# Sums of squares by transposes, and other orders of work in the first and the last chunk

### What does this kernel compute?

```python
xn = layernorm(x)
# branch 1
a  = causal_dwconv(rmsnorm(xn, g0)) + xn        # depthwise, 3 taps, then 256x256
h  = min_gru(rmsnorm(a, g1))                    # a first-order recurrence along the tokens
b  = h + a
s  = gelu(rmsnorm(b, g2) @ w1.T + b1) @ w2.T + b2 + b   # 1024 hidden
# branch 2, all operands in blocks of 16 rounded to FP4 values
q  = fp4_quant_dequant
f  = q(silu(q(xn) @ q(w_gate).T) * (q(xn) @ q(w_up).T)) @ q(w_down).T   # 704 hidden
out = x + s * silu(f)

def rmsnorm(x, gamma):
    n = jnp.sqrt(jnp.sum(x * x, axis=-1, keepdims=True))
    return x / jnp.maximum(n, 1e-12) * x.shape[-1] ** 0.5 * (gamma + 1.0)
```

### Which lines change?

- `sum_squares`: four transposes of the squares into a whole bank, in place of four products with a column of ones; `clamp_sums` first reduces the bank along its free axis.
- The remainders of branch 2's weights: TensorE writes the transposed weights again, adds the rounded part times minus the identity onto them, and ScalarE copies the result. Before, VectorE subtracted.
- The first chunk has another order on VectorE, ScalarE and TensorE.
- The last chunk has a `tail` of its own on the three engines: down products ahead of the second products of branch 1, and each tile's outputs as they come.
- GpSimd's sum of output and residual, in all chunks that it does but the last, also waits for five remainders of the activations (`actlo_ready`).
- GpSimd's low weights in the first chunk wait for VectorE's `xslo_ready`.

```diff
@@ GpSimd
             def output_sum(c):
                 pool.wait_ge(sg_ready, T * (c + 1))
+                if c < B - 2:
+                    pool.wait_ge(actlo_ready, KF * (c + 1) + 5)
                 pool.wait_ge(xres_ready, 16 * (c + 1))
                 nc.gpsimd.tensor_tensor(o[:], o[:], x_res[:], ALU.add).then_inc(out_ready, 1)
...
@@ VectorE
                 dve.wait_ge(ss_done, n + 1)
-                V.tensor_scalar(ss_row[:], bank[:, 0:T], 1.0 / D, NORM_FLOOR_SQ / D, ALU.mult,
+                s = steps.mark(V.tensor_reduce(ss_sum[:], bank.rearrange("p (t f) -> p t f", f=P), AX.X, ALU.add))
...
-            def down_weight_low(e):
-
-                dve.wait_ge(dnhi_ready, e + 1)
-                cut = slice(e * P, (e + 1) * P)
-                V.tensor_tensor(dn_lo[:, :, cut], hqt_ps, dn_hi[:, :, cut].bitcast(F32),
-                                ALU.subtract).then_inc(dnlo_ready, 1)
...
+            def tail(c):
+                ratios = fp4_ratios(hid[:, 1, :], NBI, hidden_scales(c, 1))
+                hidden_values(c, 1, fp4_round(NBI, ratios))
+                ratios = fp4_ratios(hid[:, 2, :], NBI, hidden_scales(c, 2))
+                hidden_low(c, 0)
+                rounded = fp4_round(NBI, ratios)
+                gelus_low(c, range(KF // 2))
+                hidden_values(c, 2, rounded)
+                gelus_low(c, range(KF // 2, KF))
+                hidden_low(c, 1)
...
@@ ScalarE
+            def weight_low(p):
+
+                act.wait_ge(wqm_done, p + 1)
+                for lo, src in weight_places(p, gu_lo):
+                    last = A.copy(lo, src)
+                last.then_inc(wqlo_ready, 1)
...
+            def tail(c):
                 hq_columns(c, 0)
-                if front:
-                    front_xq(c + 1)
-                gelus_high(c, range(KF // 2, KF))
-                silu_f(c, 0, w_ps[:, 2 if front else 0, :])
+                for j in range(KF // 2, KF):
+                    gelus(c, (j,))
+                    gelus_high(c, (j,))
+                for t in range(1, T):
+                    hq_columns(c, t)
+                    silu_f(c, t - 1, w_ps[:, (t - 1) % 2, :])
+                silu_f(c, T - 1, w_ps[:, (T - 1) % 2, :])
...
@@ TensorE
                 for t in range(T):
-                    last = M.matmul(bank[:, t:t + 1], sqs[:, t * P:(t + 1) * P], ones[:, 0:1],
-                                    start=True, stop=True)
+                    last = M.transpose(bank[:, t * P:(t + 1) * P], sqs[:, t * P:(t + 1) * P], ident[:])
                 last.then_inc(ss_done, 1)
...
+            def weight_rest(p):
+
+                pe.wait_ge(wqhi_ready, p + 1)
+                weight_columns(p, False)
+                places = weight_places(p, gu_hi)
+                for i, (hi, bank) in enumerate(places):
+                    last = M.matmul(bank, minus_ident[:], hi, start=False, stop=i == len(places) - 1)
+                last.then_inc(wqm_done, 1)
...
+            def tail(c):
+                hq_transposes(c, 0, (sg_ready, T * c))
+                ff1(c, range(KF // 2, KF))
+                for t in range(T):
+                    if t >= 2:
+                        pe.wait_ge(g_ready, T * c + t - 1)
+                    down(c, t, w_ps[:, t % 2, :])
+                    if t < T - 1:
+                        hq_transposes(c, t + 1, (hqtlo_ready, T * c + t + 1))
+                    ff2(c, t, gu_ps[:, t // 2, t % 2, :], None)
```

More of the change, by code:

```diff
@@ L93, in mixed_recurrent_kernel @@
         ident = sb("ident", [P, P])
-        ones = sb("ones", [P, P])
+        minus_ident = sb("minus_ident", [P, P], F32R)
         neg_half = sb("neg_half", [P, T])
@@ L129, in mixed_recurrent_kernel @@
         x1 = sb("x1", [P, KD, L])
+        ss_sum = sb("ss_sum", [P, T])
         ss_row = sb("ss_row", [P, T])
@@ L187, in mixed_recurrent_kernel @@
         wqhi_ready = sem("wqhi_ready")
+        minus_ready = sem("minus_ready")
+        wqm_done = sem("wqm_done")
+        dnm_done = sem("dnm_done")
         wqlo_ready = sem("wqlo_ready")
@@ L323, in _ @@
             steps = Steps(pool_step)
-            nc.gpsimd.memset(ones[:], 1.0)
             constants = steps.mark(nc.gpsimd.memset(neg_half[:], -0.5))
@@ L364, in first @@
                 rms_scale(0)
+                pool.wait_ge(xslo_ready, KD)
                 low_weights(1)
                 rms_scale(1)
+                pool.wait_ge(xslo_ready, 2 * KD)
+                low_weights(2)
                 layernorm_scales(1, 3)
-                low_weights(2)
             def body(c, front):
@@ L521, in clamp_sums @@
                 dve.wait_ge(ss_done, n + 1)
-                V.tensor_scalar(ss_row[:], bank[:, 0:T], 1.0 / D, NORM_FLOOR_SQ / D, ALU.mult,
+                s = steps.mark(V.tensor_reduce(ss_sum[:], bank.rearrange("p (t f) -> p t f", f=P), AX.X, ALU.add))
+                dve.wait_ge(dve_step, s)
+                V.tensor_scalar(ss_row[:], ss_sum[:], 1.0 / D, NORM_FLOOR_SQ / D, ALU.mult,
                                 ALU.max).then_inc(ss_ready, 1)
@@ L550, in recurrence @@
                 V.tensor_tensor(x1[:, k, :], take[:, k, :], x1[:, k, :], ALU.add).then_inc(x2_ready, 1)
[L552 to L556, removed]
             def output(c, t, bank):
@@ L585, in weight_scales, with weight_ratios, weight_values @@
                 return fp4_scales(rows, tiles * NBD)
-            def weight_values(p, scales):
+            def weight_ratios(p, scales):
                 rows, tiles = weight_rows(p)
-                rounded = fp4_round(tiles * NBD, fp4_ratios(rows, tiles * NBD, scales))
+                return fp4_ratios(rows, tiles * NBD, scales)
+            def weight_values(p, ratios):
+                _, tiles = weight_rows(p)
+                rounded = fp4_round(tiles * NBD, ratios)
                 if p >= 2:
-                    dve.wait_ge(wqt_done, p - 1)
+                    dve.wait_ge(wqm_done, p - 1)
                 fp4_values(hq[:, p % 2, 0:tiles * D], tiles * NBD, rounded).then_inc(wq_ready, 1)
@@ L599, in down_weight @@
                     dve.wait_ge(ld_dn, 16)
-                dve.wait_ge(wqt_done, NFULL + e)
+                dve.wait_ge(wqm_done, NFULL + e)
                 quantise(dn_rows[:, e, :], hq[:, e, 0:NI], NBI).then_inc(wq_ready, 1)
-            def down_weight_low(e):
-                dve.wait_ge(dnhi_ready, e + 1)
-                cut = slice(e * P, (e + 1) * P)
-                V.tensor_tensor(dn_lo[:, :, cut], hqt_ps, dn_hi[:, :, cut].bitcast(F32),
-                                ALU.subtract).then_inc(dnlo_ready, 1)
             carried = {}
@@ L616, in first @@
                 front_taps(0)
-                weight_values(0, weight_scales(0))
-                front_fp4_low(0)
[L619 to L623, removed]
+                weight_values(0, weight_ratios(0, weight_scales(0)))
+                ratios = weight_ratios(1, weight_scales(1))
+                add_squares(0)
+                weight_values(1, ratios)
+                clamp_sums(0, w_ps[:, 0, :])
+                front_fp4_low(0)
+                ratios = weight_ratios(2, weight_scales(2))
                 scaled(0, x1, w_ps[:, 1, :], (x1_ready, KD))
-                weight_low(1)
+                weight_values(2, ratios)
                 scaled_low(0)
-                weight_values(2, weight_scales(2))
-                weight_values(3, weight_scales(3))
-                weight_low(2)
+                weight_values(3, weight_ratios(3, weight_scales(3)))
                 recurrence(0, 0)
-                weight_low(3)
                 recurrence(0, 1)
-                weight_values(4, weight_scales(4))
+                scales = weight_scales(4)
                 add_squares(1)
-                weight_values(5, weight_scales(5))
+                weight_values(4, weight_ratios(4, scales))
                 clamp_sums(1, gu_ps[:, 0, 0, :])
-                weight_low(4)
+                weight_values(5, weight_ratios(5, weight_scales(5)))
                 scaled(1, x1, gu_ps[:, 0, 1, :], (x2_ready, KD))
-                weight_low(5)
                 scaled_low(1)
                 down_weight(0)
+                front_moments(1)
                 down_weight(1)
-                down_weight_low(0)
-                front_moments(1)
-                down_weight_low(1)
                 front_rows(1)
@@ L654, in first @@
                 ratios = fp4_ratios(hid[:, 0, :], NBI, hidden_scales(0, 0))
+                dve.wait_ge(dnm_done, KD)
                 hidden_values(0, 0, fp4_round(NBI, ratios))
@@ L701, in body, with last_output @@
                     front_taps(c + 1)
[L702 to L705, removed]
-                if front:
-                    front_fp4_low(c + 1)
[L709 to L716, removed]
+                    carried["ratios"] = fp4_ratios(hid[:, 1, :], NBI, hidden_scales(c, 1))
+                    hidden_low(c, 0)
+                    front_fp4_low(c + 1)
+            def last_output(t):
```

(138 more changed lines are left out.)

### What did one profiled run look like?

How to read it: one execution, slowest core, us unless ns; L and a number is a source line. 1 busy time by engine, 2 the same in 40 slices (tenths; PEclk the granted TensorE clock), 3 DMA queues, 4 the chain that set the end, 5 groups by cost and what they waited for, 6 DMA issues and landing times.

```text
span 1103.8 us, 18004 instructions
## 1 busy us (share of the span) xinstructions
PE 1054.5 (96%) x6818; PEld 960.0 (87%) x6818; DVE 932.8 (85%) x1702; ACT 602.9 (55%) x952; POOL 148.8 (13%) x124
## 2 busy tenths in 40 slices
PE   3489999999999999999999999999999999999987
PEld 2367999989899998989999898999989899998977
DVE  6979888888988898898889889888988988888855
ACT  4444465564746556474654737465473746547451
POOL 1220110202011020201201020020102102010010
PEclk9679999999999999999999999999999999999999
DMA  7000010010201001010100101010010101001010
GB/s 243 1 1 20 1 58 1 1 59 1 58 1 58 1 1 58 1 58 1 58 1 2 58 1 58 1 58 2 1 58 1 58 1 58 1 1 39 1 39 20
DMA packets 29364, 31.43 MB, mean 28 GB/s; under 512 B 1120, under 2 KB 28512, under 8 KB 29280
## 3 DMA queue, kind: packets, MB, share of 16 engines
q1 hardware_dynamic: 28448, 29.43, 8.6%
q10 hardware_dynamic: 832, 0.87, 0.2%
HBM read 21.90 MB, written 8.39 MB: 27 GB/s over the span
## 4 chain that ended last, share of the span: by engine, by line
PE 93%; DVE 5%; ACT 1%; issue 1%; DMA 0%; POOL 0%; ACTq 0%; DVEq 0%; POOLq 0%
PE gu_ps L955 47%; PE w_ps L955 33%; PE w_ps L1019 4%; PE w_ps L973 1%; PE gu_ps L1002 1%; PE w_ps L962 1%; PE w_ps L1070 1%; PE gu_ps L962 1%; PE w_ps L1002 1%; PE gu_ps L1011 1%; PE w_ps L1011 1%; DVE q_y L406 0%; DVE xn L452 0%; DVE q_amax L394 0%; DMA ident<-identity_dram 0%
## 5 line engine op out<-in xcount | busy, mean ns | idle before, releaser
L955 PE MATMUL gu_ps<-gu_hi,xq_hi 128*128 128x352 f32 x512 | 168.0, 328 | 0.8 <-DVE hid L489 0.6
L955 PE MATMUL gu_ps<-gu_lo,xq_hi 128*128 128x352 f32 x512 | 165.8, 324 | 0.0
L955 PE MATMUL gu_ps<-gu_hi,xq_lo 128*128 128x352 f32 x512 | 165.5, 323 | 0.0
L955 PE MATMUL w_ps<-w_hi,act_hi 128*128 128x256 f32 x480 | 139.6, 291 | 0.0
L955 PE MATMUL w_ps<-w_hi,act_lo 128*128 128x256 f32 x480 | 134.6, 280 | 0.0
L955 PE MATMUL w_ps<-w_lo,act_hi 128*128 128x256 f32 x480 | 134.6, 280 | 0.0
L810 ACT ACTIVATE g<-w_ps 128x256 f32<-128x256 f32 x64 | 24.6, 384 | 173.1 <-PE w_ps L955 173.0
L955 PE MATMUL w_ps<-dn_hi,hqt_hi 128*128 128x256 f32 x384 | 116.9, 304 | 2.0 <-DVE hqt_lo L512 2.0
L489 DVE TENSOR_TENSOR hid<-sl,gu_ps 128x704 f32<-128x704 f32 x64 | 56.8, 888 | 70.3 <-PE gu_ps L955 69.6
L345 POOL TENSOR_TENSOR inv_rms<-ss_row,neg_half 128x4 f32<-128x4 f32 x32 | 40.8, 1275 | 531.5 <-DVE ss_row L522 531.5
L955 PE MATMUL w_ps<-dn_lo,hqt_hi 128*128 128x256 f32 x384 | 108.7, 283 | 0.0
(11 more groups left out here) (127 smaller groups left out, 2636.5 us busy)
## 6 DMA issues: line engine op xcount, KB each, us to landing
x_in<-x_dram SPq DMA_DIRECT2D x16, 512.0 KB, 5.9
x_res<-x_dram SPq DMA_DIRECT2D x16, 512.0 KB, 5.2
out_dram<-o SPq DMA_DIRECT2D x15, 512.0 KB, 3.5
act<-w_t_dram SPq DMA_DIRECT2D x1, 1024.0 KB, 11.2
w_f<-w_t_dram SPq DMA_DIRECT2D x1, 1024.0 KB, 13.7
w_f<-w_down_dram SPq DMA_DIRECT2D x1, 704.0 KB, 9.2
hid<-w_gate_dram SPq DMA_DIRECT2D x1, 640.0 KB, 6.0
hid<-w_up_dram SPq DMA_DIRECT2D x1, 640.0 KB, 9.2
```

Of the source, the lines that this page charges most:

```text
L955: done = M.matmul(psum, l, r, start=first and i == 0, stop=last and i == len(terms) - 1)
```

### How fast was the old version?

| what | before |
|---|---|
| median of three runs (lowest to highest) | 1106.31 us (1105.49 to 1107.91) |
| profiled execution, its time and its span | 1105.67 us, 1103.8 us |
| TensorE busy in the span | 1054.5 us (96%) |
| VectorE / ScalarE / GpSimd busy | 932.8 / 602.9 / 148.8 us |
| TensorE, VectorE busy from 500 to 567 us | 67.00, 58.13 us |
| TensorE busy from 20 to 40, 40 to 60, 60 to 80 us | 11.48, 10.54, 16.25 us |
| granted TensorE clock in these three stretches | 0.76, 0.67, 0.80 |
| TensorE busy from 1070 to 1104 us, granted clock | 25.88 us of 34, 0.90 |
| VectorE: the subtractions into gu_lo, all six | 4.2 us |
| VectorE: the subtractions into dn_lo, both | 1.9 us |
| VectorE: one reduction of 128x512 in the first chunk | 0.68 us |

### What was expected?

The prediction took TensorE, with no idle time between the first and last chunk, as the bound. Gains of 9 us (middle chunks), 3 us (first) and 5.5 us (last) sum to 17.5 us, so 1089 us, range 1081 to 1099.

### What happened to the run time?

New time over old: 0.9826, so faster.

| | before | after |
|---|---|---|
| median (lowest to highest, 4 runs each) | 1105.9 us (1103.69 to 1107.91) | 1086.52 us (1085.88 to 1087.35) |
| ratio, 95% interval | | 0.9826 (0.9805 to 0.9846) |
| span of the profiled execution | 1103.8 us | 1085.5 us |
| TensorE, VectorE busy | 1054.5, 932.8 us | 1043.1, 934.2 us |

The kernel became 19.4 us faster, 1.7%, and the interval lies clear of 1. Three marks on TensorE, which both traces have, cut the span into stages: the start of the first sum of squares of the second chunk, of the same sum fourteen chunks on (the last chunk's), and of the second sum in the last chunk.

What follows compares the result with a forecast made beforehand.

Steps and rivals of the forecast that it cites:

- TensorE is the limit in mid-kernel, and a sum costs it 0.48 us less: Between first and last chunk TensorE never idles; transposes take 0.43 us for 0.91, in 31 places, at most 15 us.
- Part of it returns through the longer chain, 0.3 us a chunk: Second sum of a chunk: reduction and hand-over cost 0.75 us against 0.49 us of slack, so about 0.3 us idle.
- VectorE's extra work of 1.5 us a chunk fits: Middle chunks: VectorE's added 1.5 us per chunk fits in its 8.9 us of slack.
- The way in which it would have ended slower: VectorE's reductions delay its gate and up products, TensorE waits 1.5 us more every chunk, about 1115 us; slower had chance 0.05.
- The first chunk gives 3 us net: First chunk: TensorE waited 11.9 us for quantised weights; remainders of 4.2 and 1.9 us leave VectorE; 3 us net taken.
- The last chunk gives 5.5 us: Last chunk: down product fills a 3.99 us wait, 2.1 us of shorter waits, no SiLU after the last product: 5.5 us.
- the sum of 17.5 us: Whole kernel: total predicted gain, 9 + 3 + 5.5 us, giving 1089 us.
- The middle chunks' term: Middle chunks: 0.96 us less 0.3 us returned, or 0.65 us per chunk, 9 us over 14 chunks.

### Why was the prediction right, and where a term was off?

The forecast was 1089 us in a range of 1081 to 1099, faster; 1086.5 us was measured. The mechanism in mid-kernel was right; that the total came so close is partly luck, as terms that were off in both directions cancel. The main cause is that TensorE, busy without a gap through the fourteen middle chunks, got less to do in each: with the sums of squares by transposes as the only change the kernel took 1095.61 us against 1105.73, 10.1 us of the 19.4, and a middle chunk fell from 64.53 to 64.00 us. The last chunk's own order is the second cause, 7.7 us by itself (1098.01 us), and the first chunk's the third, 4.9 us by itself (1100.82 us).

**TensorE is the limit in mid-kernel, and a sum costs it 0.48 us less. Right.** The sum that held it for 0.91 us holds it for 0.42, the other 0.36 in place of 0.81. The sum is four small products of the squares with a column of ones before, four transposes of the squares after. Both kinds are in full float32. The trace of before has eight records for four products of one column each, 128 weights loaded for every one of them (191 ns), and a transpose has one record with a load of 141 ns. The Trainium skill, "FP8 and Floating Point Precision", section "TensorE Precision Notes", puts true float32 at four passes through the array. By records the trace shows two for each product and one for each transpose; whether a record holds more than one pass no run here shows.

**Part of it returns through the longer chain, 0.3 us a chunk. Right in kind, a little small.** The forecast set 0.75 us of reduction against 0.49 us of slack between GpSimd's power and the transposes that read it. From the start of the sum to the end of the power the chain takes 2.95 us in place of 2.62, since the cheaper transposes give back part of the reduction; the reader is due 0.49 us sooner; and of the 0.49 us of slack 0.06 us is a hand-over that stays. That makes 0.33 + 0.49 - 0.43, or about 0.39 us. With the reduction left out a middle chunk took 63.58 us in place of 63.98, and the kernel 1080.26 us: 0.4 us a chunk is what returns. The idle time in the profile is only 0.22 us; the rest is the overlap of two neighbouring products that a stop destroys. A chunk gained 0.55 us, forecast 0.65. Over the fourteen chunks that is 7.7 us, where 9 were forecast; 0.5 us more lies in the last chunk, up to its second sum.

**VectorE's extra work of 1.5 us a chunk fits. Right.** In the middle chunks nothing on TensorE waits for VectorE after the change. The way in which it would have ended slower, products of gate and up that come late, needed 1.5 us of waiting a chunk; there is none. (Its price of 1115 us does not follow: 14 times 1.5 us on top of 1089 is 1110.) In fact VectorE's load in a middle chunk grew by 0.1 us only, from 55.91 to 56.03 us on the mean of twelve chunks: the two reductions added 1.4 us, but GpSimd's sum of output and residual, which now waits for five remainders, no longer slows one of VectorE's small instructions, 0.20 us in place of 1.38. The forecast did not see this, and did not need it: without that wait VectorE's load is 57.13 us, and a chunk still takes 63.98 us.

**The first chunk gives 3 us net. Near the measured figure, in part by luck.** The 3 us were chosen and not added up from terms. The wait for quantised weights went from 11.9 us to between 0.7 and 1.8 us, but new waits and TensorE's added transposes took most of it. The profile of the changed kernel shows 2.4 us for this stage; that of the kernel with the first chunk's part alone 5.15, and two variants of the changed kernel, without GpSimd's wait and without the reduction, 4.4 and 3.7. 3 us lies inside. But 1.5 us of the 2.4 us, and as much of the 5.15 and of the 4.4, is a spell at the lower clock that the profile of the kernel before has near the end of its first chunk and these three have not: there 16 products start 0.21 us apart, where they start 0.12 us apart in the changed kernel. The clock's levels in the first chunk differ from profile to profile, and the forecast left them out. Another thing looked like a gain and was none: ScalarE's first instruction is now the negated identity, so that the table load of 1.28 us, which used to stand between GpSimd's result and the first normalised rows, runs at 2.7 us, ahead of all data. TensorE's first transposes start 0.8 us sooner by it, but its next ones wait for VectorE's quantised rows and start at 16.79 us, where they started at 16.26.

**The last chunk gives 5.5 us. The term was too small; 7.7 us measured.** The forecast took a wait of 3.99 us as filled by a down product moved ahead of it, and 2.1 us of shorter waits; these add up to more than 5.5 us, and it does not say what it took off. The down product takes 2.1 us and cannot fill 4 us: 1.77 us of that wait are left, and all waits of this stretch fell by 4.3 us, from 6.1 to 1.8. What the forecast left out is the clock. In the kernel before, TensorE's 4 us of idle time were followed by a spell at the lower clock, in which 44 products took 7.82 us at a granted clock of 0.63; with the wait filled by 15 products that nobody reads the same 44 took 5.53 us at 1.00, and the kernel as a whole ended 2.4 us sooner (1103.35 us). In the changed kernel the granted clock is 1.00 to the end, and the same products, now in two pieces, take 5.3 us, 2.6 us less. How much this gives depends on the profile: two other kernels with the old last chunk took 6.56 and 6.67 us for these products, so against them it is 1.3 to 1.4 us. At the end the output follows the last product without a SiLU, and the kernel ends 3.1 us after that product in place of 3.5. The sum by transposes adds hardly anything here: with the last chunk's order as the only change this stage took 49.39 us, with everything 49.31.

**GpSimd's waiting sum.** The forecast gave it no term, and in time it has none: without the wait the kernel took 1085.87 us, 63.98 us a chunk.

So the sum of 17.5 us stands for 18.3 us in the two profiles. The middle chunks' term was 1.3 us too large, or 0.9 with the part of the last chunk ahead of its second sum; the last chunk's was 2.2 us too small, about the size of the spell at the lower clock that was left out; and the first chunk's was 0.6 us too large, with 1.5 us of what was measured due to the clock.

### What carries over to other kernels?

When one engine's queue has no gap, cost every small instruction in it by the start of the next one, in steady state, and look for a form that holds the engine for less time, even if it hands more work to an engine with slack. Then follow the result's chain back to that engine: whatever the chain grows beyond its slack returns, and costs more than the idle time that the profile shows (0.4 us a chunk for 0.22 us shown). At the ends of the kernel price an idle TensorE twice, the wait itself and the products behind it that run at the lower clock. And before a stage at either end is judged by two profiles, compare the clock levels in it: here they were worth 1 to 3 us.

### What did the runs show of the hardware?

- A product of a 128x128 float32 block with one column takes over twice the time of the block's transpose at the upper clock: 0.81 to 0.91 us for four against 0.36 to 0.42 us.
- Adding 3.76 us of products into a wait of 3.99 us made the kernel 2.4 us faster (interval of the ratio 0.9968 to 0.9988); in the two profiles 2.3 of 2.7 us lie behind that wait, where the granted clock is 1.00 in place of 0.63. The length of the spell at the lower clock varied between the profiles of three kernels with the same last chunk (mean clock 0.63, 0.77 and 0.77 over the same 44 products). The Trainium skill, "TensorE: Matmul & The Clock Gate", section "What's actually happening", says that the number of products at the lower clock differs between runs of one kernel; the windows, of three kernels, agree as far as they go.
- A stop that the profile counts as 0.22 us costs a full TensorE queue 0.38 us, since the next product would have started 0.16 us before the modelled end of the last.
- A small VectorE instruction on 128x64 elements that ran during GpSimd's sum of 128x1024 elements (2.40 us) took 1.37 us; with GpSimd's sum moved elsewhere it took 0.20 us. Only the overlap differed between these two kernels; TensorE was the limit in both, and the time did not change.
